# A gated convolution mixer and a mixture of experts: the gate map with tokens on partitions, multiplied into the normed rows in place

### What does this kernel compute?

```python
def _L0_conv_ref(x, ...):                       # x is already layer-normed over its 256 channels
    x_h, x_w = gx.mean(axis=3), gx.mean(axis=2)
    xh_g, xw_g = split(einsum('oc,bcln->boln', w1, concat(x_h, x_w)) + b1)
    gated = gx * sigmoid(xh_g) * sigmoid(xw_g)
    x1 = groupnorm(gated) * gn_gamma + gn_beta
    x2 = einsum('oc,bchw->bohw', w_pw, depthwise3x3(gx, w_dw) + b_dw) + b_pw
    fm = abs(rfft2(gx, norm='ortho')).mean(axis=-1)
    freq_feat = bilinear_resize(fm, h, w) * w_fp.sum(axis=1) + b_fp
    s1, s2 = softmax(x1.mean((-2, -1))), softmax(x2.mean((-2, -1)))
    wts = einsum('bc,bchw->bhw', s1, x2) + einsum('bc,bchw->bhw', s2, x1)
    return gx * sigmoid(wts[:, None] + freq_feat)

x = x + _L0_conv_ref(_ln_c(x), ...)
t = _to_tokens(x)                               # 2048 tokens of 256
S = sigmoid(_ln_t(t) @ Wg); G, I = top_k(S, 2)  # 8 experts
t = t + sum over the two experts e of G_e * (gelu(_ln_t(t) @ W1[e] + b1[e]) @ W2[e] + b2[e])
```

### Which lines change?

The gate map is made with tokens on partitions: the gated rows and the lines of the taps become the stationary operand of the products, and `coefw` and a small summing matrix `s4` the moving one. The field and the bias, the same for all channels of a group but for a factor, are summed per group by two sets of products (`fields`), copied into partitions 96 to 127 of `lines`, and enter the map with the shifted taps. The sigmoid is taken over one image at once, and one VectorE instruction per token block multiplies `sigmoid + dev` into the normed rows in place. The statistics and the written rows use that product; GpSimd adds the mean back to make `xt`. The logits come from these rows turned by TensorE and copied by ScalarE. ScalarE writes the padded tiles directly for all images; GpSimd, which copied six of them, sums the squared parts instead of VectorE.

```diff
+        lines = place(0, 0, EXPERT).bitcast(F32).rearrange("p (b n) -> p b n", b=B)
-        TAP_ORDER, TAP_BANK, BACK = [0, 1, 2, 3, 4, 6, 5, 7], [6, 7, 6, 7, 6, 7, 2, 7], [3, 5]
+        TAP_BANK, TURN_BANK, FIELD_BANK = [6, 7, 2, 3, 6, 7, 2, 3], [6, 7], 4
...
+SQ_RING = 4
+SCALED_AT = {1: (0, 2), 3: (2, 4), 5: (4, 6), 6: (6, 7), 7: (7, 8)}
...
 # GpSimd
-            for b in range(POOL_PADS):
-                pool.wait_ge(tr_copied, b + 1)
-                g.tensor_copy(inner(2 * b, 2), xc[:, b % 2, :].rearrange("p (t h w) -> p t h w", t=2, w=W))\
-                    .then_inc(padded, 1)
...
+            def power(t):
+                pool.wait_ge(sq_done, t + 1)
+                g.tensor_tensor(out=mag[:, t, :], in0=sq[:, t % SQ_RING, 0:NF], in1=sq[:, t % SQ_RING, NF:2 * NF],
+                                op=ALU.add).then_inc(mag_done, 1)
...
+            for t in range(2 * (B - 2)):
+                power(t)
...
+            for t in range(2 * (B - 2), NT):
+                power(t)
+                row_gates(2 * (t - 12), 2 * (t - 12) + 2)
+            row_gates(8, NT)
...
-                    g.tensor_tensor(
-                        out=rf[:, u % 2, s * PX:(s + 1) * PX].rearrange("p (i j) -> p i j", j=W),
-                        in0=cc("resize").unsqueeze(2).broadcast_to([P, H, W]),
-                        in1=fm[:, t, :].unsqueeze(1).broadcast_to([P, H, W]), op=ALU.mult).then_inc(rf_done, 1)
...
+            def mean_again(b):
+                pool.wait_ge(t_done, b + 1)
+                for k in (2 * b, 2 * b + 1):
+                    ins = g.tensor_scalar(xt[:, k, :], xln_tok[:, k, :], mv[:, k, 0:1], None, ALU.add)
+                ins.then_inc(mean_back, 1)
+            for b in range(B):
+                mean_again(b)
+                if b in SCALED_AT:
+                    scales(*SCALED_AT[b])
...
 # ScalarE
+                    if r == 1:
+                        a = nc.scalar.activation(to, of, ACT.Identity, bias=cc("ident")[q, BFP_ROW:BFP_ROW + 1])
...
+            def field_rows(part, q):
+                act.wait_ge(field_mm, part + 1)
+                nc.scalar.activation(field_lines(part, q), field_ps(q), ACT.Copy).then_inc(field_act, 1)
...
+            shift(4)
+            for q in range(2):
+                field_rows(0, q)
             def sigmoids(u):
                 act.wait_ge(map_done, u + 1)
-                for t in (2 * u, 2 * u + 1):
...
-                    nc.scalar.activation(sig[:, t % 2, :], ps[:, WB[u % 2], (t % 2) * PX:(t % 2 + 1) * PX],
-                                         ACT.Sigmoid, bias=bias[:, t:t + 1]).then_inc(sig_done, 1)
+                if u >= 2:
+                    act.wait_ge(t_done, u - 1)
+                nc.scalar.activation(sig[:, u % 2, :, :], ps[:, WB[u % 2], :].rearrange("p (k c) -> p k c", k=2),
+                                     ACT.Sigmoid).then_inc(sig_done, 1)
+            def turned_t(b):
+                act.wait_ge(tT_mm, b + 1)
+                if b >= 2:
+                    act.wait_ge(lg_mm, b - 1)
+                nc.scalar.activation(tT[:, b % 2, :, :], ps[:, TURN_BANK[b % 2], :].rearrange("p (a n) -> p a n", a=HALVES),
+                                     ACT.Copy).then_inc(tT_done, 1)
...
             for u in range(B):
                 sigmoids(u)
-                if u in (0, 1, 4, 5):
-                    shift(u + 4 if u < 2 else u + 2)
-                if u > SCALES_BEHIND:
-                    rows(u - SCALES_BEHIND - 1)
-            for b in range(B - SCALES_BEHIND - 1, B):
+                if u >= 2:
+                    turned_t(u - 2)
+                if u < 3:
+                    shift(u + 5)
+                if u < 2:
+                    field_rows(1, u)
+                if u >= 5:
+                    rows(u - 5)
+            turned_t(B - 2)
+            rows(3)
+            turned_t(B - 1)
+            for b in range(4, B):
                 rows(b)
 # TensorE
-                if b > 0:
-                    x_logits(b - 1)
-            x_logits(B - 1)
...
-                pe.matmul(ps[:, WB[u % 2], :], cst[0:96, CONST["spread"]], shifted[slot_of(u)][0:96, :],
-                          start=True, stop=False)
...
-                    pe.matmul(ps[:, WB[u % 2], (t % 2) * PX:(t % 2 + 1) * PX], coefw[:, t % 4, :], gated[:, t, :],
-                              start=False, stop=False)
-                pe.wait_ge(rf_done, 2 * u + 2)
-                pe.matmul(ps[:, WB[u % 2], :], wfpd[:, :], rf[:, u % 2, :], start=False, stop=True)\
-                    .then_inc(map_done, 1)
+            def gated_products(u):
+                if u >= 2:
+                    pe.wait_ge(sig_done, u - 1)
+                for a in range(HALVES):
+                    t = 2 * u + a
+                    pe.wait_ge(coef_done, t + 1)
+                    for k in range(2):
+                        pe.matmul(map_at(u, k, a), gated[:, t, k * P:(k + 1) * P], coefw[:, t % 4, :],
+                                  start=(a == 0 and k == 0), stop=False, skip_group_check=True)
+            def line_products(u):
+                pe.wait_ge(shift_done, u + 1)
+                pe.wait_ge(field_act, 2 if u < B // 2 else 4)
+                pe.wait_ge(field_dve, 2 if u < B // 2 else 4)
+                for k in range(2):
+                    for a in range(HALVES):
+                        m = pe.matmul(map_at(u, k, a), lines[:, u, a * PX + k * P:a * PX + (k + 1) * P], s4[:, :],
+                                      start=False, stop=True, skip_group_check=True)
+                m.then_inc(map_done, 1)
+            def fields(part):
+                at = slice(part * NT // 2, (part + 1) * NT // 2)
...
+                for j in range(4):
+                    pe.matmul(field_at(j), fsum[:, j * P:(j + 1) * P], fm[:, at, :].rearrange("p t h -> p (t h)"),
+                              start=(j == 0), stop=False, skip_group_check=True)
+                if part == 0:
+                    pe.wait_ge(small_ready, 5)
+                for j in range(4):
+                    m = pe.matmul(field_at(j), gsum, bterm[:, at].unsqueeze(2).broadcast_to([P, NT // 2, H]),
+                                  start=False, stop=True, skip_group_check=True)
+                m.then_inc(field_mm, 1)
+            def turn_t(b):
+                if b >= 2:
+                    pe.wait_ge(lg_done, b - 1)
+                pe.wait_ge(t_done, b + 1)
+                for a in range(HALVES):
+                    for k in range(2):
+                        m = pe.transpose(ps[:, TURN_BANK[b % 2], (2 * a + k) * P:(2 * a + k + 1) * P],
+                                         xln_tok[:, 2 * b + k, a * P:(a + 1) * P], ident)
+                m.then_inc(tT_mm, 1)
+            def logits(b):
+                pe.wait_ge(tT_done, b + 1)
+                for k in range(2):
+                    for a in range(HALVES):
+                        m = pe.matmul(ps[:, TURN_BANK[b % 2], k * E:(k + 1) * E], tT[:, b % 2, a, k * P:(k + 1) * P],
+                                      wgc[:, a, :], start=(k == 0 and a == 0), stop=(a == HALVES - 1), skip_group_check=True)
+                m.then_inc(lg_mm, 1)
...
+            fields(0)
...
+            gated_products(0)
+            taps(7)
+            line_products(0)
+            gated_products(1)
+            line_products(1)
+            fields(1)
+            for u in range(2, B):
+                gated_products(u)
+                line_products(u)
...
+                turn_t(u - 2)
+                if u >= 3:
+                    logits(u - 3)
+            turn_t(B - 2)
+            logits(B - 3)
+            logits(B - 2)
+            turn_t(B - 1)
+            logits(B - 1)
-            for u in range(NT // 2):
-                rest(u)
-                if u == 2:
-                    taps(7)
-                if u >= 2:
-                    back(u - 2)
-            for b in range(B - 2, B):
-                back(b)
 # VectorE
-            def add_x(b):
-                t = xt[:, 2 * b:2 * b + 2, :].rearrange("p k (a n) -> p k a n", a=HALVES)
-                v.tensor_tensor(out=t, in0=turned(b), in1=t, op=ALU.add).then_inc(t_done, 1)
+            def gated_rows(b):
+                dve.wait_ge(sig_done, b + 1)
+                for k in range(2):
+                    at = 2 * b + k
+                    ins = v.scalar_tensor_tensor(out=xln_tok[:, at, :], in0=sig[:, b % 2, k, :], scalar=dev[:, at:at + 1],
+                                                 in1=xln_tok[:, at, :], op0=ALU.add, op1=ALU.mult)
+                ins.then_inc(t_done, 1)
...
+            for b in range(B):
+                gated_rows(b)
                 if b + 2 < B:
                     weigh(2 * b + 4)
                     weigh(2 * b + 5)
-                if 2 <= b <= B:
-                    z_logits(b - 2)
-                    add_x(b - 2)
-                    stats_t(b - 2)
+                if b == 1:
+                    field_rows(1)
+                if b >= 3:
```

(157 more changed lines are left out.)

135 lines of the change are left out of this document (39 added, 96 removed).

### What did one profiled run look like?

The page is one execution under the profiler, slowest core; times in us unless marked ns, Lnnn a source line. Parts: engine busy times, 40 slices in busy tenths (PEclk is TensorE's granted clock), DMA queues, the critical chain, the costliest instruction groups (busy, mean ns, idle before and its releaser), DMA issues.

```text
span 328.0 us, 8710 instructions
## 1 busy us (share of the span) xinstructions
PE 302.8 (92%) x3018; PEld 228.6 (70%) x3018; DVE 246.7 (75%) x669; ACT 182.4 (56%) x522; POOL 163.7 (50%) x165
## 2 busy tenths in 40 slices
PE   7999999999614889999999999999999999999992
PEld 7778634567513387888888888888888888877761
DVE  4998978669898599788888989897865656565541
ACT  4556486616865275666667676767444444445430
POOL 6324922437520625664347575657664545436343
PEclk9999999999955799999999999999999999999998
DMA  7500000002379576878777877884364343424321
GB/s 210 193 3 1 0 2 1 0 32 90 106 262 313 109 247 204 219 194 201 199 191 183 220 188 201 201 222 83 70 99 85 64 83 59 74 58 60 63 34 12
DMA packets 36362, 39.63 MB, mean 121 GB/s; under 512 B 8448, under 2 KB 32992, under 8 KB 36320
## 3 DMA queue, kind: packets, MB, share of 16 engines
q1 hardware_dynamic: 29344, 29.63, 30.3%
q0 software_dynamic: 6976, 9.46, 17.0%
HBM read 29.89 MB, written 9.18 MB: 119 GB/s over the span
## 4 chain that ended last, share of the span: by engine, by line
PE 72%; DMA 11%; DVE 11%; issue 2%; POOLq 1%; ACT 1%; POOL 0%
PE ps L933 16%; DMA out<-xt,idx 9%; PE ps L918 8%; PE ps L922 8%; PE ps L920 8%; PE ps L934 8%; PE ps L778 7%; PE ps L759 3%; PE ps L872 2%; PE ps L787 2%; PE ps L791 2%; PE ps L794 2%; DMA fb<-xn_rows,idx 2%; PE ps L731 1%; PE ps L826 1%
## 5 line engine op out<-in xcount | busy, mean ns | idle before, releaser
L696 ACT ACTIVATE fb<-ps,b1t 128x128 f32<-128x128 f32 (+7 forms) x312 | 82.0, 376 | 83.0 <-issue 80.7
L933 PE MATMUL ps<-wt,fb 128*128 x312 | 117.0, 379 | 0.0
L918 PE MATMUL ps<-fb,wt 128*128 128x128 f16 (+7 forms) x624 | 114.3, 214 | 2.4 <-DVE fb L1391 2.4
L922 PE MATMUL ps<-fb,wt 128*128 128x128 f16 (+7 forms) x624 | 114.3, 214 | 0.0
L920 PE MATMUL ps<-fb,wt 128*128 128x128 f16 (+7 forms) x624 | 114.2, 214 | 0.0
L553 POOL DMA_INDIRECT out<-xt,idx x39 | 66.7, 1711 | 82.8 <-DMA out<-xt,idx 39.6
L934 PE MATMUL ps<-wt,fb 128*128 x312 | 85.0, 272 | 0.0
L918 PEld LDWEIGHTS ps<-fb,wt 128*128 x624 | 61.0, 98 | 32.6 <-issue 2.8
L541 POOL DMA_INDIRECT fb<-xn_rows,idx x39 | 51.0, 1309 | 28.5 <-issue 11.3
L920 PEld LDWEIGHTS ps<-fb,wt 128*128 x624 | 60.4, 98 | 3.3
L922 PEld LDWEIGHTS ps<-fb,wt 128*128 x624 | 60.4, 98 | 0.0
(11 more groups left out here) (208 smaller groups left out, 402.9 us busy)
## 6 DMA issues: line engine op xcount, KB each, us to landing
wt<-w SPq DMA_DIRECT2D x32, 512.0 KB, 3.9
b2t<-b SPq DMA_DIRECT2D x39, 128.0 KB, 3.5
xn_rows<-wt SPq DMA_DIRECT2D x8, 264.0 KB, 3.3
out<-xt SPq DMA_DIRECT2D x8, 256.0 KB, 2.1
xt<-x_tok SPq DMA_DIRECT2D x4, 256.0 KB, 4.5
xt<-x_tok SPq DMA_DIRECT2D x2, 512.0 KB, 7.6
b1t<-params SPq DMA_DIRECT2D x39, 4.0 KB, 2.6
fb<-xn_rows,idx POOLq DMA_INDIRECT x39, 3.8
```

The lines of the kernel that those rows point to most:

```text
L696: a = nc.scalar.activation(hid[:, s, f * P:f * P + ROWS[n]], h_ps(s)[:, f * P:f * P + ROWS[n]], ACT.Gelu_apprx_tanh, bias=b1t[:, n % NBIAS ...
L918: pe.matmul(dst, hi, xT[:, s, c * P:c * P + rows], start=(c == 0 and f % 4 == 0), stop=False, skip_group_check=True)
L922: m = pe.matmul(dst, lo, xT[:, s, c * P:c * P + rows], start=False, stop=(c == DC - 1), skip_group_check=True)
L933: pe.matmul(y_ps(s), hhi[:, s, f * P:(f + 1) * P], w, start=(f == 0), stop=False)
```

### What were the times without the change?

| | before |
|---|---|
| time, median of 3 runs | 331.38 us (330.56 to 331.48) |
| span of the profiled execution | 328.0 us |
| TensorE busy over the span | 302.8 us (92%) |
| VectorE, ScalarE, GpSimd busy | 246.7, 182.4, 163.7 us |
| 17.7 to 36.9 us: TensorE, VectorE, ScalarE busy | 19.20, 17.94, 11.09 of 19.20 us |
| 36.9 to 55.0 us: the same | 18.07, 15.32, 14.05 of 18.10 us |
| 55.0 to 84.7 us: the same | 29.70, 21.67, 13.57 of 29.70 us |
| 84.7 to 106.0 us: the same | 7.33, 18.44, 14.53 of 21.30 us |
| 120.0 to 286.0 us: the same | 165.22, 130.07, 99.44 of 166.00 us |

### What was expected?

TensorE was taken to bound the stretch from 17.7 to 84.7 us. Front -4.0, loop -0.7 and +1.0, tail +1.3, behind the top-k -0.5 sum to -2.9 us, giving 328.4 us, range 325.0 to 331.5.

### What happened to the run time?

Run time went down by 0.7%.

| | before | after |
|---|---|---|
| time, median | 330.56 us | 328.4 us |
| ratio to before, 95% interval | | 0.993 (0.9904 to 0.9955) |
| span of the profiled execution | 328.0 us | 326.6 us |
| third tap block begins | 42.69 us | 38.59 us (-4.10) |
| last sigmoid begins | 84.71 us | 80.05 us (-4.66) |

The account below looks back on a forecast made before the run.

Parts of the forecast that it names:

- Front: Start of the rewritten stretch: the eight x-logit groups leave TensorE; 4 us won of 4.85 us on the chain.
- the six groups that the forecast counted: x-logit groups on the early chain: four at 0.79 us each and a last pair of 1.69 us, 4.85 us in all.
- VectorE's relief: Early stretch: VectorE, nearly full, loses the squared-magnitude sums to GpSimd and so should follow a shorter TensorE block; no separate size.
- Loop: Map blocks: TensorE work 27.4 against 28.1 us, 0.7 us won, and about 1 us lost to new waits on ScalarE.
- The slower outcome that the forecast feared: Map blocks bound by the ScalarE and VectorE round: 1.2 us lost in each of six, about 334.5 us; chance of slower 0.16.
- Tail: Last product's end to second top-k step: about 6.5 us instead of 5.2, 1.3 us lost to serial hand-offs and row writes.
- Behind the top-k: After the top-k: the last add and statistics leave VectorE, 0.5 us won beside the prefix product.
- Expert stage: The expert work at the end: untouched, only moves earlier; no gain or loss of its own.

### Why the prediction came out right, and the step that was off

The forecast was 328.4 us, 2.9 us below the 331.38 us it started from; measured were 328.4 us beside 330.56 us, a ratio of 0.993, about 2.3 us. That the two times agree to the tenth is luck: the gain came out 0.6 us smaller, and the kernel before 0.8 us faster than the median of its first three runs. The main cause is the one the forecast named: TensorE, which bound the first stage, lost the eight groups of small products that made the x part of the logits. With these products alone put back the kernel took 331.07 us beside 330.27 us for the kernel before (ratio 1.0002), and the third tap block began at 42.25 us instead of 38.59 us.

**Front, forecast 4.0 us won: 4.10 us.** The net is right, but it is made of two numbers that the forecast did not have. Without a wait TensorE would have begun the small products behind the first taps 5.6 us earlier (4.10 + 1.52): beside the six groups that the forecast counted, two earlier ones (12.80 and 16.23 us) are gone, and TensorE begins to turn the fifth image at 19.56 us instead of 21.14 us. It then waits 1.52 us (36.36 to 37.88 us) for sums of VectorE, the end of a chain of gates over ScalarE, GpSimd and VectorE. VectorE's relief, which was to let it follow a shorter TensorE block, mattered little: with the squared sums back on it the tap block slipped by 0.63 us, and the kernel took 329.44 us.

A group of four such products has only 8 columns each, yet took 0.79 us, against 0.89 us for four with 128 columns. The trace has two load records of 128 stationary columns for each float32 product: eight in 0.79 us, 99 ns each. That the loads set the price of the small products is a reading of these rows; no run varied them alone. The Trainium skill, "TensorE: Matmul & The Clock Gate", section "LDWEIGHTS (loading the stationary operand)", puts a load's time down to the columns of the stationary operand, for 128 of them about 107 ns (an estimate by its formula). The 99 ns at full clock lie near it; at half clock the changed kernel's last group took 1.87 us, 234 ns a record, and there the measurement decides.

**Loop, forecast 0.3 us lost: 0.56 us won** (third tap block to last sigmoid, 42.02 to 41.46 us). The prices held nearly: 0.79 us for logits, 0.44 us for transposes where 0.49 was expected, 0.99 and 0.89 us for an image's two groups of products where 0.86 each was expected. TensorE's waits between 61 and 75 us are 0.28, 0.39 and 0.53 us, 1.2 us where 1 was forecast; all three end with VectorE, while the forecast named ScalarE. The forecast spread the turning work over all eight images within the loop, while three transposes and four groups of logits lie behind the last map and were paid for in the tail. The slower outcome that the forecast feared, 1.2 us more in each of six blocks, would have given 335.6 us on top of its 328.4 us, not the 334.5 us it stated; it did not come.

**Tail, forecast 1.3 us lost: 2.6 us lost. This is the step that was off.** The forecast took 6.5 us from the last map to the second top-k step; it took 7.79 us (5.19 before). It gave two reasons, a longer row of hand-offs and ScalarE's row writes between them. The row writes were not one in the order as built: with them moved away alone the last copy began 4.59 us behind the last sigmoid, and with them in place 4.58, 4.70 and 5.41 us in three traces, in each of which ScalarE stood idle ahead of that copy, waiting for TensorE's transposes. The hand-offs alone do not explain it either: sigmoid, gating, transposes, copy, logits, copy and the first top-k step add up to 3.8 us by their rows (an estimate: 0.61 + 0.88 + 0.44 + 0.61 + 0.79 + 0.19 + 0.30), less than the 5.19 us before, of which 3.25 us were VectorE's adds and statistics of two images.

Missing from the sum was what TensorE still had to do there: three transposes and four groups of logits, 4.5 us at the prices above, where before three turns of 0.93 us lay behind the last map. In this queue the last image's transposes, whose rows were ready at 81.6 us, waited until 83.96 us behind the logits of two images. Missing, too, was the clock: TensorE's granted clock fell from 1.00 to 0.50 (2.4 to 1.2 GHz), after a stretch of waits (0.46 and 0.69 us) and 8-column products, and the last logits took 1.87 us. With products whose results nobody reads put in the waits the clock stayed at full, the same logits took 1.06 us and the tail 6.86 us. In both traces of the changed kernel's variants with such products the clock stayed at full up to the last logits' end; in all five traces without them, its own and four variants', it had fallen by then. The moment of the fall differs from trace to trace, and with it the tail: with its code untouched it took 7.61, 7.79 and 8.50 us.

With the last transposes moved ahead the tail took 7.27 us: the copy behind them then waited 1.4 us, for the buffer that the sixth image's logits read and for row writes. With all three mended (last transposes ahead, unread products in the waits, row writes behind the copies) it took 6.34 us. So 1.45 us of the loss are these three together, one trace each, and how they share it is not shown. The remaining 1.15 us lie on TensorE: in that trace the chain runs along it without a gap for the 4.6 us up to the end of the last logits, 1.10 us of them the unread products. What the tail would take with the clock held up and no such products was not tried.

The Trainium skill, "TensorE: Matmul & The Clock Gate", section "HAM oscillation — how this bites in real kernels", says that waits for transfers between short bursts of products bring the clock down, and that the next burst then starts slow. The traces agree in kind, with waits for other engines: 1.00 up to the last logits with the waits filled, 0.50 without.

**Behind the top-k, forecast 0.5 us won: 0.2 us.** From the second top-k step to the token table 12.98 us became 12.80 us. The last add and statistics did leave VectorE, but before they ran beside the prefix product, and VectorE now waits 1.37 us for that product. From the token table to the first turn of gathered rows another 0.36 us were won (9.12 to 8.76 us), for which the forecast had no term.

**Expert stage, forecast untouched.** From the first turn of gathered rows to the last scaling 173.95 us became 173.94 us. In the two profiled executions the scatters behind it took 38.35 and 39.49 us; in that of the kernel with all three edits of the tail 38.44 us. No run ties this to the change.

So the right total is partly luck, errors that in part cancel: 0.9 us too little won in the loop, against 1.3 us too little lost in the tail and 0.3 us too much hoped for behind the top-k.

### What carries over to other kernels?

On an engine that is busy without a gap, work taken away comes off the end even if it is small, until another engine's chain binds (here a wait of 1.52 us). Price a small product by a measured row and not by its columns: 8 columns took 0.79 us a group, 128 took 0.89 us. Behind the last large product, list what each engine's program order still leaves there and which buffers it waits for, and walk that chain link by link before it is lengthened; here it was a queue of small products on TensorE, not the count of hand-offs. Where TensorE begins to wait in such a chain, also look at its granted clock there.

### What did the runs show of the hardware?

The new wait of 1.5 us at 36.4 us is followed in some executions by a loss longer than itself. In two of the six profiled executions that have it, the clock fell to half behind it, and the third tap block took 9.6 us instead of 7.91 us. This is a stretch of such an execution, that of the kernel with the row writes moved:

```profile
40.00:42.00 2.00, 2.00 (x3) 0.57 (x2) 2.00 (x6) 1.59 (x3) 2.00 (x3) 0.50 0.00 0
```

The kernel before, and the changed kernel with the small products put back, have no such wait, and their one trace each no such fall there. Two traces against six do not show that the wait is the cause, and whether this makes part of the changed kernel's spread (326.67 to 332.06 us, beside 329.21 to 336.42 us before) was not tried.
